# Normalising the input with tokens in columns, its means and deviations fetched through DRAM

## The chip, the cores and the metric

The kernel runs on one core of a Trainium2 chip. The metric is the device time of one execution in microseconds, and the median of several runs is given. A core has five instruction queues that run side by side and meet only through semaphores: TensorE (PE, matrix products into PSUM), VectorE (DVE), ScalarE (ACT), GpSimd (POOL, which works on SBUF only) and SyncE (SP, which here only issues DMAs).

## The reference

Sixteen sequences of 256 tokens with 128 features are normalised, and the normalised input feeds a causal attention with 16 heads of 64 and a gated mixing layer. Both results are added to the input.

```python
xn = _layernorm(x, axis=-1)                      # x: (16, 256, 128), eps 1e-5
# attention
qkv = jnp.einsum('bse,ehd->bshd', xn, qkv_w) + qkv_b
q, k, v = jnp.split(qkv, 3, axis=-1)
logits = jnp.einsum('bqhd,bkhd->bhqk', q, k) / jnp.sqrt(64)
probs = jax.nn.softmax(jnp.where(mask, logits, large_negative), axis=-1)
attn = jnp.einsum('bqhd,hde->bqe', jnp.einsum('bhqk,bkhd->bqhd', probs, v), out_w) + out_b
# mixing with the token before
x_prev = jnp.concatenate([zeros, xn[:, :-1, :]], axis=1)
r = jax.nn.sigmoid((mu_r * xn + (1 - mu_r) * x_prev) @ W_r.T)
k_act = jnp.square(jax.nn.relu((mu_k * xn + (1 - mu_k) * x_prev) @ W_k.T))
out = x + attn + r * (k_act @ W_v.T)
```

## The kernel before

A batch is one sequence. It takes four steps (t = 0 to 3), each of four heads. Three things are in flight in a step: the scores and softmax of this step's heads, the transposes of the probabilities of the step before, and the products with the values of the step before that. Beside these, every step has "side jobs" (`JOBS`), which make the projections for coming steps in two PSUM banks, `ps_side0` and `ps_side1`, in turn. Products of full precision are made as three products of rounded parts, "hi" and "lo", which is why the normalised input is needed as `xnT_hi` and `xnT_lo`, both with features in partitions and tokens in columns (128 x 256).

All weights stay in SBUF. The order of every engine's queue is written out by hand in its `step_work`; there is no planner. A loop runs the four steps for batches 1 to 14; the steps before it (numbers -4 to 3) and after it are written out.

The next batch's input is prepared during the current batch, in these steps:

- SyncE loads `x_in` (tokens in partitions) at t=0, L305. It also stores `y` (L310) and loads `x_res`, the transposed input for the residual (L313), at t=2.
- At t=1 DVE makes the statistics (`bn_stats` L795, `bn_aggr` L801), GpSimd adds eps (L360) and raises to -0.5 (`rstd`, L363), and DVE, late in the step, writes `xn` (L827), still with tokens in partitions.
- At t=2 TensorE transposes `xn` in two 128 x 128 pieces into `ps_side1` (job "xT", L441), after the turns of the probabilities (L506) and ahead of the value products (L547). ACT, as its last work in the step, copies it to `xnT` (L651) and casts it to `xnT_hi` (L652).
- At t=3 DVE's first instruction is `xnT_lo` = `xnT` - `xnT_hi` (L819), ahead of masking the scores and taking their maxima (L741). TensorE's first side job of t=3 projects the next batch's first queries and keys from the two parts. GpSimd makes `x_step` from `xnT` (L372).

GpSimd also normalises the probabilities of two of the four heads (L352), squares the mixing layer's activation (`k_act` L366, `k_act_hi` L368, at t=2) and takes its lower part (`k_act_lo` L386). DVE normalises the other two heads (L758) and copies three of four transposed heads out of PSUM (`probsT`, L767). ACT's `attnT_hi` (L680) and DVE's `attnT_lo` (L770) split the attention result for TensorE's output projection. `x_res`, `xT` and `outT` have features in partitions; the host transposes the input and output.

Of the kernel before, what the change touches and what calls it, by code (L numbers as in the profile page):

```python
# [5 lines left out]
ALU = mybir.AluOpType  # L6
# [31 lines left out]

JOBS = ((("qk", 2), ("qk", 3), ("v", 0), ("v", 1)),
        (("qk", 4), ("qk", 5), ("qk", 6), ("mix_rk",)),  # L40
        (("qk", 7), ("v", 2), ("v", 3), ("xT",)),
        (("qk", 0), ("qk", 1), ("mix_v",)))
AHEAD = {(2, "xT"), (3, "qk")}
KINDS = ("mix_rk", "mix_v", "qk", "v", "xT")


DVE_HEADS = (0, 2, 3)
# [79 lines left out]


def build(nc, x, xT, qkv_w, qkv_b, out_w, out_b, w_r, w_k, w_v, mu_r, mu_k, outT):
    with ExitStack() as ctx:  # L130
        def sb(name, shape, dt=F32):
            return ctx.enter_context(nc.sbuf_tensor(name, shape, dt))
# [27 lines left out]
        var_eps = sb("var_eps", [P, QB])  # L160
        rstd = sb("rstd", [P, QB])
        xn = sb("xn", [P, QB, E])
        xnT = sb("xnT", [E, 1 + TOKENS])
        xnT_hi, xnT_lo = sb("xnT_hi", [E, TOKENS], F32R), sb("xnT_lo", [E, TOKENS], F32R)
        qk = sb("qk", [P, PAIRS, 2 * TOKENS])
# [51 lines left out]
        mean_done = sem("mean_done")  # L217
        var_done = sem("var_done")
        rstd_done = sem("rstd_done")
        xn_done = sem("xn_done")  # L220
        xnT_done = sem("xnT_done")
        xnT_hi_done = sem("xnT_hi_done")
# [32 lines left out]
        out_done = sem("out_done")  # L255
        y_done = sem("y_done")

        side_free = {"xT": xnT_hi_done, "qk": qk_ready, "v": v_ready, "mix_rk": relu_done, "mix_v": gated_done}

        block = ctx.enter_context(nc.Block())  # L260
        CONSTS = 6
# [29 lines left out]
        @block.sync  # L291
        def _(sync):
            def load_weights():
                for n, heads in enumerate(CHUNKS):
                    if n == len(CHUNKS) - 1:
                        sync.dma_start(wo[:], out_w.rearrange("(c p) e -> p c e", p=P)).then_inc(wo_in, 16)
                    sync.dma_start(wqkv[:, heads, :], qkv_w[:, heads, :]).then_inc(qkv_w_in[n], 16)
                sync.dma_start(wr_sb[:], w_r).then_inc(mix_in, 16)
                sync.dma_start(wk_sb[:], w_k).then_inc(mix_in, 16)
                sync.dma_start(wv_sb[:], w_v).then_inc(mix_in, 16)  # L300

            def step_work(s):
                if s.t == 0 and s.batch(1):
                    wait(sync, xn_done, s.count(1, 1))
                    sync.dma_start(x_in[:], rows(s, 1)).then_inc(x_in_loaded, 16)  # L305
                if s.number() == START:
                    load_weights()
                if s.t == 2 and s.batch(-1):
                    wait(sync, y_done, s.count(1, 0))
                    sync.dma_start(outT[:, columns(s, -1)], y[:]).then_inc(y_free, 16)  # L310
                if s.t == 2 and s.batch():

                    sync.dma_start(x_res[:], xT[:, columns(s, 0)]).then_inc(x_res_loaded, 16)  # L313

            run(sync, step_work)
            sync.wait_ge(y_free, 16 * (BATCHES + 1))

        @block.gpsimd
        def _(pool):
# [36 lines left out]
            def step_work(s):  # L356
                norm_head(s.back(1), 3)
                if s.t == 1 and s.batch(1):
                    wait(pool, mean_done, s.count(1, 2))
                    pool.tensor_tensor(var_eps[:], mean_var[:, :, 1], eps[:], ALU.add).then_inc(var_done, 1)  # L360
                    wait(pool, var_done, s.count(1, 2))
                    wait(pool, xn_done, s.count(1, 1))
                    pool.tensor_tensor(rstd[:], var_eps[:], rsqrt_exp[:], ALU.pow).then_inc(rstd_done, 1)  # L363
                if s.t == 2 and s.batch():
                    wait(pool, relu_done, s.count(1, 1))
                    pool.tensor_tensor(k_act[:], k_relu[:], k_relu[:], ALU.mult).then_inc(k_act_done, 1)  # L366
                    if not s.first_batch():
                        pool.tensor_tensor(k_act_hi[:], k_relu[:], k_relu[:], ALU.mult).then_inc(k_act_hi_done, 1)  # L368
                if s.t == 3 and s.batch(1):
                    wait(pool, xnT_done, s.count(1, 2))  # L370
                    wait(pool, mix_done, s.count(1, 1))
                    pool.tensor_tensor(x_step[:], xnT[:, 1:], xnT[:, 0:TOKENS],  # L372
                                       ALU.subtract).then_inc(step_done, 1)
# [38 lines left out]
        def _(pe):  # L412
# [15 lines left out]
            def side_work(s, i):  # L428
# [4 lines left out]
                last, n = s.job_before(i)  # L433
                if last.has_job(n):
                    wait(pe, side_free[JOBS[last.t][n][0]], last.job(n))
                    if s.number() == -1 and JOBS[last.t][n][0] == "xT":
                        pe.wait_ge(xnT_done, 1)
                if kind == "xT":
                    wait(pe, xn_done, s.job(i))
                    for b in range(QB):  # L440
                        mm = pe.transpose(out[:, b * P:(b + 1) * P], xn[:, b, :], ident[:])  # L441
                elif kind == "qk":
                    if s.number() is not None and s.number() < STEPS:
                        pe.wait_ge(weights_split[chunk_of(2 * what[0])], 2)
                    wait(pe, xnT_split, s.count(1, 1 + s.ahead(i)))
# [27 lines left out]
                elif kind == "mix_v":  # L473
# [3 lines left out]
                    else:  # L477
                        wait(pe, k_act_split, s.count(1, 0))
                        mm = split_product(out[:, 0:TOKENS], [w[:] for w in mix_w[2]], (k_act_hi[:], k_act_lo[:]))
                mm.then_inc(side_done[kind], 1)  # L480

            def score_pair(s, j):
                pair = PAIRS_PER * s.t + j
# [78 lines left out]
            def step_work(s):  # L562
# [10 lines left out]
                    turn_head(s, k)  # L573
                side_work(s, 3)
                if s.number() == -2:
                    products_of_zeros(WARM_UP[1])
                pv_work(s)

# [39 lines left out]
        def _(act):  # L618
# [11 lines left out]
            def side_work(s, i):  # L630
# [11 lines left out]
                elif kind == "v" and s.number() != 0:  # L642
# [1 line left out]

                    wait(act, pv_done, s.count(STEPS, 2 * (half + 1) - STEPS))
                    act.copy(v[:, b, half * V_COLS:(half + 1) * V_COLS], out[:]).then_inc(v_ready, 1)
                elif kind == "xT":
                    if not s.first_input():
                        wait(act, mix_done, s.count(1, 1))
                        wait(act, xnT_split, s.count(1, 1))  # L650
                        act.copy(xnT[:, 1:], out[:, 0:TOKENS]).then_inc(xnT_done, 1)  # L651
                    act.copy(xnT_hi[:], out[:, 0:TOKENS]).then_inc(xnT_hi_done, 1)  # L652
                elif kind == "mix_rk":
                    wait(act, gated_done, s.count(1, 0))
                    act.activation(r_tanh[:], out[:, 0:TOKENS], ACT.Tanh, scale=0.5)
                    act.activation(k_relu[:], out[:, TOKENS:2 * TOKENS],
                                   ACT.Relu).then_inc(relu_done, 1)
# [24 lines left out]
            def step_work(s):  # L682
# [14 lines left out]
                copy_head(s, 1)  # L697
                exp_head(s, 3)
                side_work(s, 3)
                if s.number() in (START, -2):  # L700
                    upper_weights(0 if s.number() == START else 1)

# [23 lines left out]
        def _(dve):  # L726
# [52 lines left out]
            def mix_work(s):  # L779
# [12 lines left out]
                if s.t == 1 and s.batch(1):  # L792
# [2 lines left out]
                        last = dve.bn_stats(stats[:, b, :], x_in[:, b, :])  # L795
                    last.then_inc(stats_done, 1)
                    wait(dve, stats_done, s.count(1, 2))
                    wait(dve, xn_done, s.count(1, 1))
                    dve.memset(clear[:, GROUP:GROUP + 1], 0.0)
                    for b in range(QB):  # L800
                        last = dve.bn_aggr(mean_var[:, b, :], stats[:, b, :])  # L801
# [18 lines left out]
                                          ALU.subtract).then_inc(xnT_split, 1)  # L820

            def late_work(s):
                if s.t == 1 and s.batch(1):
                    wait(dve, rstd_done, s.count(1, 2))
                    wait(dve, side_done["xT"], s.count(1, 1))
                    for b in range(QB):
                        last = dve.tensor_scalar(xn[:, b, :], x_in[:, b, :], mean_var[:, b, 0:1], rstd[:, b:b + 1],  # L827
                                                 ALU.subtract, ALU.mult)
# [98 lines left out]
```

## Time and profile before

| | us |
|---|---|
| median of 3 runs | 506.12 (506.07 to 506.39) |
| the profiled execution's own time | 506.1 |
| its span, first to last instruction | 504.3 |
| TensorE busy | 498.5 (99%) |
| VectorE busy | 433.0 (86%) |
| ScalarE busy | 432.2 (86%) |
| GpSimd busy | 227.5 (45%) |

The profile is of one execution. Times in the timelines are microseconds from the span's start. An engine's busy time includes neither semaphore waits nor the issuing of DMAs. Instructions of one engine overlap a little in these records, so that the distance from one start to the next says more about the cost of one than its duration does. A bracket behind a row gives the idle time ahead of the instruction and what ended it.

### The profile page before, as it was taken

How to read it: one execution, taken by the hardware profiler on the slowest of the kernel's cores; microseconds unless marked ns; L12 is line 12 of the kernel's file. 1: busy time of each engine (PE TensorE's matmuls, PEld its weight loads, DVE VectorE, ACT ScalarE, POOL GpSimd, SP SyncE). 2: the span in 40 equal slices, each digit the busy share in tenths (PEclk: the TensorE clock that was granted, in tenths of full speed). 3: DMA queues.
4: the chain of work that ended last, by engine and by line, in shares of the span. 5: the costliest groups of instructions: out<-in, count | busy, mean ns of one | idle time of the engine just before them, and what ended most of it. 6: DMA issues, size and time to landing. Idle time of an engine off the chain costs nothing.

```text
span 504.3 us, 16411 instructions
## 1 busy us (share of the span) xinstructions
PE 498.5 (99%) x4377; PEld 429.4 (85%) x4377; DVE 433.0 (86%) x2266; ACT 432.2 (86%) x1542; POOL 227.5 (45%) x420
## 2 busy tenths in 40 slices
PE   8999999999999999999999999999999999999997
PEld 7878888888888888888888888888888888888886
DVE  5998898898888888898888988988888988988876
ACT  5898898898898988988988988988989889889884
POOL 5774435354453444425444353544524444254441
DMA  6000000101001010010100001010010100100000
GB/s 213 14 2 2 23 10 0 31 0 31 0 0 31 0 31 0 0 31 0 31 0 21 10 0 31 0 31 0 0 31 0 31 0 0 31 0 21 3 22 12
DMA packets 11599, 8.78 MB, mean 17 GB/s; under 512 B 1472, under 2 KB 11072, under 8 KB 11584
## 3 DMA queue, kind: packets, MB, share of 16 engines
q1 hardware_dynamic: 11008, 8.59, 5.6%
q8 instruction: 7, 0.11, 0.1%
q10 hardware_dynamic: 576, 0.01, 0.1%
q14 instruction: 8, 0.07, 0.0%
HBM read 6.50 MB, written 2.10 MB: 17 GB/s over the span
## 4 chain that ended last, share of the span: by engine, by line
PE 96%; DVE 2%; issue 1%; ACT 1%; DMA 0%; POOL 0%; DVEq 0%; ACTq 0%; POOLq 0%
PE ps_side L424 32%; PE ps_head L492 19%; PE ps_attn L547 18%; PE ps_head L506 17%; PE ps_out L424 9%; PE ps_side L441 1%; DMA x_in<-x 0%; PE ps_side L547 0%; ACT qk L640 0%; DVE scores L741 0%; DVE probsT L767 0%; DVE xn L827 0%; DVE probs L758 0%; PE ps_out L537 0%; ACT probs L664 0%
## 5 line engine op out<-in xcount | busy, mean ns | idle before, releaser
L664 ACT ACTIVATE probs<-scores,neg_top 128x128 f32<-128x128 f32 (+1 forms) x512 | 229.5, 453 | 60.5 <-DVE neg_top L741 60.5
L352 POOL TENSOR_TENSOR probs<-probs,inv_total 128x128 f32<-128x128 f32 (+1 forms) x256 | 124.3, 506 | 232.0 <-DVE inv_total L751 232.0
L741 DVE CUSTOM_DVE_ANT_0 scores<-ps_head,mask 128x128 f32<-128x128 f32 (+1 forms) x512 | 156.9, 353 | 33.0 <-issue 32.9
L640 ACT ACTIVATE qk<-ps_side,bias 128x256 f32<-128x256 f32 x256 | 104.6, 460 | 0.7 <-PE ps_side L424 0.7
L767 DVE COPY probsT<-ps_head 128x384 f32<-128x384 f32 x191 | 97.0, 547 | 7.4 <-PE ps_head L506 4.0
L492 PE MATMUL ps_head<-qk 64*128 64x256 f32 (+1 forms) x1024 | 101.1, 337 | 0.6 <-ACT probsT L674 0.3
L664 ACT ACTIVATION_READ_ACCUMULATOR probs<-scores,neg_top 128x1 f32 x512 | 100.0, 195 | 0.0
L492 PEld LDWEIGHTS ps_head<-qk 64*128 64x128 f32 x1024 | 83.3, 187 | 17.6 <-issue 10.8
L547 PE MATMUL ps_attn<-probsT,v 128*64 128x256 f32 x992 | 94.3, 332 | 0.1
L506 PE MATMUL ps_head<-ident,probs 128*128 128x128 f32 x768 | 94.3, 273 | 0.0
L506 PEld LDWEIGHTS ps_head<-ident,probs 128*128 128x128 f32 x768 | 86.6, 141 | 4.5 <-issue 0.2
L547 PEld LDWEIGHTS ps_attn<-probsT,v 128*64 128x64 f32 x992 | 61.4, 136 | 30.9 <-DVE probsT L767 5.7
L758 DVE TENSOR_SCALAR probs<-probs,inv_total 128x128 f32<-128x128 f32 (+1 forms) x256 | 77.0, 343 | 2.9
L424 PE MATMUL ps_side<-xnT_hi,wq_hi 128*128 128x256 f32 x128 | 42.6, 333 | 0.6 <-ACT qk L640 0.5
L741 DVE DVE_READ_ACCUMULATOR2_ANT neg_top<- 128x1 f32 x512 | 42.6, 83 | 0.0
L770 DVE TENSOR_TENSOR attnT_lo<-ps_attn,attnT_hi 128x512 fp32r<-128x512 f32 x62 | 42.5, 686 | 0.0
L751 DVE RECIPROCAL inv_total<-total 128x2 f32<-128x2 f32 x256 | 40.0, 156 | 0.2 <-ACT probs L664 0.2
L680 ACT CAST attnT_hi<-ps_attn 128x512 fp32r<-128x512 f32 x62 | 36.9, 595 | 1.3 <-PE ps_attn L547 1.1
L424 PE MATMUL ps_out<-attnT_hi,wo_hi 128*128 128x256 f32 x128 | 37.9, 296 | 0.0
L424 PE MATMUL ps_side<-xnT_lo,wk_hi 128*128 128x256 f32 x128 | 36.0, 281 | 0.0
L424 PE MATMUL ps_side<-xnT_lo,wq_hi 128*128 128x256 f32 x128 | 36.0, 281 | 0.0
L424 PE MATMUL ps_out<-attnT_hi,wo_lo 128*128 128x256 f32 x128 | 36.0, 281 | 0.0
(115 smaller groups left out, 861.1 us busy)
## 6 DMA issues: line engine op xcount, KB each, us to landing
x_in<-x SPq DMA_DIRECT2D x16, 128.0 KB, 2.1
x_res<-xT SPq DMA_DIRECT2D x16, 128.0 KB, 2.2
outT<-y SPq DMA_DIRECT2D x16, 128.0 KB, 1.8
wqkv<-qkv_w SPq DMA_DIRECT2D x4, 384.0 KB, 6.0
wo<-out_w SPq DMA_DIRECT2D x1, 512.0 KB, 8.6
mix_wr<-w_r SPq DMA_DIRECT2D x1, 64.0 KB, 7.0
mix_wk<-w_k SPq DMA_DIRECT2D x1, 64.0 KB, 6.4
mix_wv<-w_v SPq DMA_DIRECT2D x1, 64.0 KB, 6.1
```

The source lines that it names most:

```text
L352: last = pool.tensor_tensor(block_probs, block_probs, inv_total[:, k, b:b + 1].to_broadcast([P, width]), ALU.mult)
L424: mm = pe.matmul(out, weights[a], acts[b], start=first and n == 0, stop=last and n == len(parts) - 1)
L492: mm = pe.matmul(ps_head[2 * j + n][:, cols], qk[at, pair, b * P:(b + 1) * P], qk[at, pair, TOKENS:TOKENS + (b + 1) * P], start=True, stop ...
L506: mm = pe.transpose(ps_head[k][:, cols], probs[:, u.t % 2, k, cols], ident[:])
L547: mm = pe.matmul(out[at, queries], v[:, b, h * D:(h + 1) * D], probsT[:, u.t % 2, 2 * j + n, cols], start=(b == 0), stop=(b == QB - 1))
L640: last = act.activation(qk[:, p, cols], out[:, cols], ACT.Identity, bias=bias[:, n, p:p + 1])
L664: last = act.activation(probs[:, s.t % 2, k, cols], scores[:, k, cols], ACT.Exp, bias=neg_top[:, k, b:b + 1], scale=-1.0, accum_out=total[ ...
L741: last = dve.tensor_tensor_reduce(scores[:, k, cols], ps_head[k][:, cols], mask[:, cols], -D ** -0.5, HIGHEST, ALU.add, ALU.min, neg_top[: ...
L751: dve.reciprocal(inv_total[:, k, :], total[:, k, :]).then_inc(inv_done, 1)
L758: last = dve.tensor_scalar(block_probs, block_probs, inv_total[:, k, b:b + 1], None, ALU.mult)
L767: dve.tensor_copy(probsT[:, u.t % 2, k, :], ps_head[k][:, 0:CAUSAL]).then_inc(probsT_dve, 1)
L770: dve.tensor_tensor(attnT_lo[:, u.slot(), cols], out, attnT_hi[:, u.slot(), cols].bitcast(F32), ALU.subtract).then_inc(attnT_split, 1)
```

## The change

For every batch but the first, the normalised transposed input is no longer made by transposing. The mean and `rstd` of each token (two numbers for each of 2 x 128 tokens, tokens in partitions) are written to a small DRAM tensor `moments` (2 x 256) by two DMAs at t=1, in runs of one 4-byte number. One DMA reads it back into all 128 partitions as `moments_all` (128 x 2 x 256). The transposed input of the next batch is loaded as `x_next` at t=0. At t=2 GpSimd subtracts the means and multiplies by the deviations, straight into `xnT`. ACT casts `xnT_hi` from `xnT` in SBUF instead of PSUM. The first batch's input goes the old way, through a function of its own, `first_xT`. The load of `x_in` now waits for the statistics instead of for `xn`.

```diff
-        (("qk", 7), ("v", 2), ("v", 3), ("xT",)),
+        (("qk", 7), ("v", 2), ("v", 3)),
...
+    moments = nc.dram_tensor("moments", (2, TOKENS), F32).ap()
...
@@ sync, step_work
                 if s.t == 0 and s.batch(1):
-                    wait(sync, xn_done, s.count(1, 1))
+                    if s.number() == 0:
+                        sync.wait_ge(xn_done, 1)
+                    wait(sync, stats_done, s.count(1, 1))
                     sync.dma_start(x_in[:], rows(s, 1)).then_inc(x_in_loaded, 16)
+                    if not s.first_input():
+                        wait(sync, centred_done, s.count(1, 0))
+                        sync.dma_start(x_next[:], xT[:, columns(s, 1)]).then_inc(x_next_loaded, 16)
+                if s.t == 1 and s.batch(1) and not s.first_input():
+                    wait(sync, rstd_done, s.count(1, 2))
+                    for n, of in enumerate((mean_var[:, :, 0], rstd[:])):
+                        sync.dma_start(moments[n, :].rearrange("(b p) -> p b", p=P), of,
+                                       allow_slow_non_contiguous=True).then_inc(moments_out, 16)
+                    wait(sync, moments_out, s.count(32, 32))
+                    wait(sync, xnT_done, s.count(1, 1))
+                    sync.dma_start(moments_all[:], moments.partition_broadcast(P)).then_inc(moments_in, 16)
...
@@ gpsimd, step_work, between k_act_hi and the normalisation of head 1
-                    wait(pool, xn_done, s.count(1, 1))
+                    wait(pool, moments_out, s.count(32, 0))
                     pool.tensor_tensor(rstd[:], var_eps[:], rsqrt_exp[:], ALU.pow).then_inc(rstd_done, 1)
...
+                if s.t == 2 and s.batch(1) and not s.first_input():
+
+                    wait(pool, x_next_loaded, s.count(16, 16))
+                    wait(pool, moments_in, s.count(16, 16))
+                    pool.tensor_tensor(centred[:], x_next[:], moments_all[:, 0, :],
+                                       ALU.subtract).then_inc(centred_done, 1)
+                    wait(pool, centred_done, s.count(1, 1))
+                    wait(pool, mix_done, s.count(1, 1))
+                    wait(pool, xnT_split, s.count(1, 1))
+                    pool.tensor_tensor(xnT[:, 1:], centred[:], moments_all[:, 1, :], ALU.mult).then_inc(xnT_done, 1)
...
@@ tensor, side_work
-                if kind == "xT":
-                    wait(pe, xn_done, s.job(i))
-                    for b in range(QB):
-                        mm = pe.transpose(out[:, b * P:(b + 1) * P], xn[:, b, :], ident[:])
...
@@ scalar, step_work, last in t=2
-                elif kind == "xT":
-                    if not s.first_input():
-                        wait(act, mix_done, s.count(1, 1))
-                        wait(act, xnT_split, s.count(1, 1))
-                        act.copy(xnT[:, 1:], out[:, 0:TOKENS]).then_inc(xnT_done, 1)
-                    act.copy(xnT_hi[:], out[:, 0:TOKENS]).then_inc(xnT_hi_done, 1)
...
+                if s.t == 2 and s.batch(1):
+                    if s.first_input():
+                        act.wait_ge(first_xT_done, 1)
+                        act.copy(xnT_hi[:], ps_side[1][:, 0:TOKENS]).then_inc(xnT_hi_done, 1)
+                    else:
+
+                        wait(act, side_done["v"], s.count(STEPS, STEPS))
+                        wait(act, xnT_done, s.count(1, 2))
+                        act.copy(xnT_hi[:], xnT[:, 1:]).then_inc(xnT_hi_done, 1)
...
@@ vector, late_work
-                if s.t == 1 and s.batch(1):
+                if s.t == 1 and s.first_input():
                     wait(dve, rstd_done, s.count(1, 2))
-                    wait(dve, side_done["xT"], s.count(1, 1))
```

On TensorE, in the loop at t=2, from the last turned head to the value products. Before:

```order
L506 MATMUL ps_head2<-ident,probs 128x128 x3
L265 REGISTER_ALU
L506 MATMUL ps_head3<-ident,probs 128x128 x3
L265 REGISTER_ALU x2
L441 MATMUL ps_side1<-ident,xn 128x128 x2
L547 MATMUL ps_attn<-probsT,v 64x256 x2
L547 MATMUL ps_attn<-probsT,v 64x128 x2
```

Now:

```order
L543 MATMUL ps_head2<-ident,probs 128x128 x3
L276 REGISTER_ALU
L543 MATMUL ps_head3<-ident,probs 128x128 x3
L584 MATMUL ps_attn<-probsT,v 64x256 x2
L584 MATMUL ps_attn<-probsT,v 64x128 x2
```

The value products follow the turned heads directly; the rest of the step is as it was.

On GpSimd, in the loop at t=2, from head 3 of the step before to the lower part of k_act. Before:

```order
L352 TENSOR_TENSOR probs<-probs,inv_total 128x256
L366 TENSOR_TENSOR k_act<-k_relu 128x256
L368 TENSOR_TENSOR k_act_hi<-k_relu 128x256
L265 REGISTER_ALU
L352 TENSOR_TENSOR probs<-probs,inv_total 128x128
L352 TENSOR_TENSOR probs<-probs,inv_total 128x256
L386 TENSOR_TENSOR k_act_lo<-k_act,k_act_hi 128x256
```

Now:

```order
L376 TENSOR_TENSOR probs<-probs,inv_total 128x256
L390 TENSOR_TENSOR k_act<-k_relu 128x256
L392 TENSOR_TENSOR k_act_hi<-k_relu 128x256
L276 REGISTER_ALU
L397 TENSOR_TENSOR centred<-x_next,moments_all 128x256
L402 TENSOR_TENSOR xnT<-centred,moments_all 128x256
L276 REGISTER_ALU
L376 TENSOR_TENSOR probs<-probs,inv_total 128x128
L376 TENSOR_TENSOR probs<-probs,inv_total 128x256
L420 TENSOR_TENSOR k_act_lo<-k_act,k_act_hi 128x256
```

The two new instructions stand ahead of the normalisation of head 1, which moves behind them with k_act_lo.

On SyncE, the whole body of the loop. Before:

```order
L305 ISA
L305 DMA x_in<-x 128x2x128
L310 ISA
L310 DMA outT<-y 128x256
L313 REGISTER_ALU
L313 DMA x_res<-xT 128x256
```

Now:

```order
L318 ISA
L318 DMA x_in<-x 128x2x128
L321 ISA
L321 DMA x_next<-xT 128x256
L276 REGISTER_ALU
L325 DMA moments<-mean_var 128x2x1
L325 DMA moments<-rstd 128x2x1
L276 ISA
L329 DMA moments_all<-moments 128x512
L334 ISA
L334 DMA outT<-y 128x256
L337 DMA x_res<-xT 128x256
```

The store of y and the load of x_res stand behind the two writes, the wait for them and the broadcast.

## Rows read from the trace of the kernel before

**Rows 1.** The page: busy times, and the chain that ended last by engine.

```profile
PE 498.5 (99%) x4377; PEld 429.4 (85%) x4377; DVE 433.0 (86%) x2266; ACT 432.2 (86%) x1542; POOL 227.5 (45%) x420
...
PE 96%; DVE 2%; issue 1%; ACT 1%; DMA 0%; POOL 0%; DVEq 0%; ACTq 0%; POOLq 0%
```

**Rows 2.** Busy time by stretch, four steps of one batch, the sum row.

```profile
sum 30.60, PE 30.60 PEld 26.36 DVE 26.66 ACT 26.80 POOL 13.56; mean PE 7.65 PEld 6.59 DVE 6.67 ACT 6.70 POOL 3.39
```

**Rows 3.** Timeline of TensorE, t=2 and t=3: start, duration (us), engine, line, instruction.

```profile
180.23 1.47 PE L506 MATMUL ps_head<-ident,probs 128*128 128x128 f32 x12
181.54 0.38 PE L441 MATMUL ps_side<-ident,xn 128*128 128x128 f32 x2
181.85 1.52 PE L547 MATMUL ps_attn<-probsT,v 128*64 128x256 f32 x16
183.30 1.58 PE L492 MATMUL ps_head<-qk 64*128 64x256 f32 x16
...
186.33 0.28 PE L424 MATMUL ps_out<-attnT_hi,wo_hi 128*128 128x256 f32 x1
...
187.39 1.47 PE L506 MATMUL ps_head<-ident,probs 128*128 128x128 f32 x12
188.79 1.52 PE L547 MATMUL ps_attn<-probsT,v 128*64 128x256 f32 x16
```

**Rows 4.** Groups by line and form: count, busy us and mean ns, idle before.

```profile
L827 DVE TENSOR_SCALAR xn<-x_in,mean_var,rstd 128x128 f32<-128x128 f32 x32 | 9.5, 339 | 1.2 <-POOL rstd L363 1.2
...
L651 ACT COPY xnT<-ps_side 128x256 f32<-128x256 f32 x15 | 5.5, 368 | 0.0
```

**Rows 5.** Timelines of ACT (first two) and DVE around the same boundary.

```profile
183.03 0.36 ACT L651 COPY xnT<-ps_side 128x256 f32<-128x256 f32 x1
183.28 0.38 ACT L652 CAST xnT_hi<-ps_side 128x256 fp32r<-128x256 f32 x1
...
179.90 0.55 DVE L758 TENSOR_SCALAR probs<-probs,inv_total 128x128 f32<-128x128 f32 x2
...
180.75 1.68 DVE L767 COPY probsT<-ps_head 128x384 f32<-128x384 f32 x3 [0.23 <-PE ps_head L506]
...
183.69 0.43 DVE L819 TENSOR_TENSOR xnT_lo<-xnT,xnT_hi 128x256 fp32r<-128x256 f32 x1 [0.34 <-ACT xnT_hi L652]
184.28 0.29 DVE L741 CUSTOM_DVE_ANT_0 scores<-ps_head,mask 128x128 f32<-128x128 f32 x1 [0.17 <-issue]
...
185.47 0.69 DVE L770 TENSOR_TENSOR attnT_lo<-ps_attn,attnT_hi 128x512 fp32r<-128x512 f32 x1
```

**Rows 6.** Timeline of GpSimd, from rstd to head 1.

```profile
172.81 0.82 POOL L363 TENSOR_TENSOR rstd<-var_eps,rsqrt_exp 128x2 f32<-128x2 f32 x1
...
179.07 0.62 POOL L368 TENSOR_TENSOR k_act_hi<-k_relu 128x256 fp32r<-128x256 f32 x1
180.60 0.97 POOL L352 TENSOR_TENSOR probs<-probs,inv_total 128x128 f32<-128x128 f32 x2 [0.92 <-DVE inv_total L751]
```

**Rows 7.** Timeline of SyncE's queue, and DMAs: count, KB each, median us to landing.

```profile
183.07 0.36 SPq L310 DMA_DIRECT2D outT<-y  x1
...
x_in<-x SPq DMA_DIRECT2D x16, 128.0 KB, 2.1
...
outT<-y SPq DMA_DIRECT2D x16, 128.0 KB, 1.8
wqkv<-qkv_w SPq DMA_DIRECT2D x4, 384.0 KB, 6.0
...
mu<-mu_k ACTq DMA_DIRECT2D x1, 0.5 KB, 4.6
```

**Rows 8.** Timelines of the first batch: GpSimd, DVE beside it, and TensorE's weight load.

```profile
28.11 2.84 POOL L406 TENSOR_TENSOR wo_lo<-wo,wo_hi 128x256 fp32r<-128x256 f32 x4
...
29.19 1.17 DVE L758 TENSOR_SCALAR probs<-probs,inv_total 128x128 f32<-128x128 f32 x2
...
33.09 0.19 PEld L424 LDWEIGHTS ps_out<-attnT_hi,wo_hi 128*128 128x128 f32 x1 [0.15 <-DVE attnT_lo L770]
```

More of the change, by code:

```diff
@@ L40 @@
         (("qk", 4), ("qk", 5), ("qk", 6), ("mix_rk",)),
-        (("qk", 7), ("v", 2), ("v", 3), ("xT",)),
+        (("qk", 7), ("v", 2), ("v", 3)),
         (("qk", 0), ("qk", 1), ("mix_v",)))
-AHEAD = {(2, "xT"), (3, "qk")}
-KINDS = ("mix_rk", "mix_v", "qk", "v", "xT")
+AHEAD = {(3, "qk")}
+KINDS = ("mix_rk", "mix_v", "qk", "v")
 DVE_HEADS = (0, 2, 3)
@@ L162, in build @@
         xn = sb("xn", [P, QB, E])
+        x_next = sb("x_next", [E, TOKENS])
+        moments_all = sb("moments_all", [E, 2, TOKENS])
+        centred = sb("centred", [E, TOKENS])
         xnT = sb("xnT", [E, 1 + TOKENS])
@@ L219, in build @@
         rstd_done = sem("rstd_done")
+        moments_out = sem("moments_out")
+        moments_in = sem("moments_in")
+        x_next_loaded = sem("x_next_loaded")
+        centred_done = sem("centred_done")
+        first_xT_done = sem("first_xT_done")
         xn_done = sem("xn_done")
@@ L256, in build @@
         y_done = sem("y_done")
-        side_free = {"xT": xnT_hi_done, "qk": qk_ready, "v": v_ready, "mix_rk": relu_done, "mix_v": gated_done}
+        side_free = {"qk": qk_ready, "v": v_ready, "mix_rk": relu_done, "mix_v": gated_done}
         block = ctx.enter_context(nc.Block())
@@ L435, in side_work @@
                     wait(pe, side_free[JOBS[last.t][n][0]], last.job(n))
-                    if s.number() == -1 and JOBS[last.t][n][0] == "xT":
-                        pe.wait_ge(xnT_done, 1)
-                if kind == "xT":
-                    wait(pe, xn_done, s.job(i))
-                    for b in range(QB):
-                        mm = pe.transpose(out[:, b * P:(b + 1) * P], xn[:, b, :], ident[:])
-                elif kind == "qk":
+                elif s.number() == -1 and i == 1:
+                    pe.wait_ge(xnT_done, 1)
+                if kind == "qk":
                     if s.number() is not None and s.number() < STEPS:
@@ L480, in side_work, with first_xT @@
                 mm.then_inc(side_done[kind], 1)
+            def first_xT():
+                pe.wait_ge(xn_done, 1)
+                for b in range(QB):
+                    mm = pe.transpose(ps_side[1][:, b * P:(b + 1) * P], xn[:, b, :], ident[:])
+                mm.then_inc(first_xT_done, 1)
             def score_pair(s, j):
@@ L575, in step_work @@
                 if s.number() == -2:
+                    first_xT()
                     products_of_zeros(WARM_UP[1])
@@ L797, in mix_work @@
                     wait(dve, stats_done, s.count(1, 2))
-                    wait(dve, xn_done, s.count(1, 1))
+                    if not s.first_input():
+                        wait(dve, moments_out, s.count(32, 0))
                     dve.memset(clear[:, GROUP:GROUP + 1], 0.0)
```

## The prediction

> **What bounds the kernel now.** I read the page first, then the per-step busy table, then the timelines of one steady batch on every engine. TensorE is busy for 99% of the span and the chain that ended last lies on it for 96% [rows 1]. Busy matmul time is modelled, so I looked for the holes instead: in the steady batch from 175.80 to 206.40 us the four steps sum to 30.60 us with TensorE busy for all of it, while DVE has 26.66 and ACT 26.80 [rows 2]. Neither of these is slack-rich: each step they wait for the step's own scores and then run almost to its end. So a gap taken out of TensorE's queue should show one to one in the time, as long as DVE and ACT still deliver what the next step needs.
>
> The place is the third step of a batch (t=2). In the TensorE rows [rows 3] the twelve transposes of the probabilities start at 180.23, the two input transposes at 181.54, the value products at 181.85, the next scores at 183.30. The fourth step (t=3) has the same pieces without input transposes: turns at 187.39, value products at 188.79.
>
> **TensorE: the removed transposes.** The two transposes show 0.31 us up to the next work (181.85 - 181.54). But that is not what leaves. With them, turns to value products take 181.85 - 180.23 = 1.62 us; without them, in t=3, 188.79 - 187.39 = 1.40 us, as the change between kinds of matmul is then paid once. The difference is 0.22 us a batch. There are 15 such steps (the ACT copy of xnT, issued only there, counts x15 [rows 4]); the first input keeps its transposes, and its order in the queue. 15 x 0.22 = 3.3 us. The upper bound is 15 x 0.31 = 4.7 us. I take 0.22, since t=3 is this very sequence.
>
> **ACT.** It loses the copy of xnT: 183.28 - 183.03 = 0.25 us of issue [rows 5]. The cast to xnT_hi then stands at 183.03 and reads SBUF instead of PSUM; nothing suggests more than some hundredths for that. It ends at about 183.45 rather than 183.66. But it now waits for GpSimd's xnT. Behind this wait ACT has queued the next attnT_hi and the whole softmax of t=3; DVE's first instruction of t=3 waits for the cast, and TensorE's first projection of the next batch waits for both halves.
>
> **DVE.** At t=1 the two normalising instructions go (0.34 us each [rows 4]), off the path: DVE then waits for the next scores anyway. At t=2 nothing is added, but see the port below.
>
> **The new chain: can xnT be there by 183.03?** rstd starts at 172.81 and takes 0.82 us: done at 173.63 [rows 6]. SyncE then issues two 1 KB writes of single 4-byte numbers. An issue takes 0.36 us [rows 7], two with their register work some 0.8. No 4-byte store is in the trace. The nearest rows: a 128 KB store lands in 1.8 us, a load in 2.1; a load of 128 single numbers took 4.6 us, while 1.5 MB of weights were under way on the same engines. I take 2.1, since steady DMA is nearly idle, and keep 4.6. Second write issued about 174.3, landed 176.4. Then the broadcast load, 256 KB: between the 2.1 of 128 KB and the 6.0 of a 384 KB load in the crowded start; I take 2.6, landed at 179.1. In that time SyncE is blocked, but its next job, the store of y, was issued at 183.07 [rows 7], and the loads of x_res, x_in and x_next come after it; the queue costs nothing. In the first batch the load of x_res moves behind the moments too, and is used only in the next batch's first step.
>
> GpSimd ends k_act_hi at 179.69 [rows 6]. It then has a hole to 180.60, where it waited for DVE. The two new instructions are 128x256 elementwise, like k_act_hi: 0.62 each, 1.3 with the semaphore between. xnT is ready at about 181.0, two microseconds before ACT asks. Cover: the landing may slip to 181.7 before ACT waits at all. The probability normalisation behind moves from 180.60 to about 181.0 and k_act_lo with it to 182.7; their readers on TensorE come in t=3, from 186.8 on. So the two DMAs and GpSimd's 1.3 us a batch are hidden, 0 us.
>
> **DVE and GpSimd at the same time.** In the new order the subtraction runs at about 179.7 to 180.3, where DVE normalises head 0 (179.90, 0.55 us [rows 5]); before, GpSimd was idle there. That such pairs hurt is in the trace: in the first batch the same DVE pair takes 1.17 us beside four GpSimd subtractions [rows 8], 0.62 more. DVE's idle pieces from there to the next scores are 0.23 (before the probsT copies), 0.34 (before xnT_lo) and 0.17 (before the scores) [rows 5]. The scores come 0.22 earlier now, which leaves 0.52. After that, attnT_lo ends at 186.16 and TensorE asks for it at 186.33 [rows 3, 5]: 0.17 more. DVE may lose 0.69 before TensorE waits. 0.62 fits, barely: cost 0, upper bound below.
>
> The Trainium skill, page "SBUF — State Buffer", section "Who interferes with whom", states that GpSimd and DVE share a port pair that whoever issues first holds for its whole instruction, when DVE runs a two-port mode or has two SBUF inputs. Row group 8 agrees in direction. By that rule taken to its end, both new instructions stand in front of DVE's pair, which is the second rival.
>
> **Sum.** 504.3 span plus 1.8 around it is the profiled run's 506.1, equal to the median 506.12. 506.1 - 3.3 = **502.8 us**. Beginning (first input, weights) and drain are unchanged: in the first batch the wo_lo splits on GpSimd move back by some 1.3 us at most and end by 32.3, before TensorE's use at 33.1 [rows 8].
>
> **Rivals.**
> (1) The moments come late; this is the one that ends slower. Place: the landing of the broadcast. ACT waits from a landing past 181.7; TensorE's loss equals its 0.22 gain when xnT_lo ends 0.4 later than the scores allow, which is a landing at 182.2, 8.6 us after rstd. Beyond that each microsecond costs 15. Against: my estimate is 5.5 us for both. For: a dependent pair of DMAs is nowhere in the trace, 4-byte stores neither. With the crowded rows, 4.6 and 6.0: 174.3 + 4.6 + 0.1 + 6.0 = 185.0, 2.8 too late, 506.1 + 42 = 548 us. One microsecond too late gives 521.
> (2) The port. If both new instructions block DVE's pair, it starts at 181.0 instead of 179.90, 1.1 later; over the 0.69 that is 0.41 on TensorE, against 0.22 won: +0.19 x 15, 509 us. If it loses 0.9, the gain is just gone. Midway 504.5. For: rows 8. Against: there, with GpSimd working back to back, the pair lost 0.62, about one instruction and not two.
> (3) The freed time isn't TensorE's to give: some other wait, such as the 0.17 before attnT_lo in other steps, takes it up. 506.1. Against: those waits run from the step's own scores, which move along.
> (4) The change of kinds costs nothing here and all 0.31 goes: 501.4.
>
> **Chances.** Forecast (502.2 to 503.4) 0.66; (4) 0.05; (2) 0.13, of which 0.08 still faster, 0.03 even and 0.02 slower; (1) 0.09; (3) 0.07. About 0.2%, 1.0 us, is what a measurement of this kernel can tell from no change. Faster by more: 0.66 + 0.05 + 0.08 = 0.79. Within: 0.03 + 0.07 = 0.10. Slower: 0.09 + 0.02 = 0.11. The range, 501.4 to 504.9, holds the forecast, (4) and the milder half of (2), 0.79; it leaves out (1), (3) and the rest of (2).
>
> **What the profile after would show.** Right: value products 1.40 us after the turns in t=2; a steady batch of 30.4 us; moments_all landing before 180; ACT with no wait for GpSimd before xnT_hi. Rival 1: ACT idle before xnT_hi, released by GpSimd, and GpSimd idle before centred, released by a DMA. Rival 2: DVE's probs pair at t=2 over 0.9 us and TensorE waiting for attnT_lo or scores at t=3. Rival 3: the gap closes at t=2 and opens as a new wait elsewhere in the batch. What would make me wrong altogether is a 4-byte store several times slower than any row here.

## The result, and the profile after

| | before | changed |
|---|---|---|
| median, us | 506.35 (6 runs) | 619.8 (6 runs, 618.8 to 624.4) |
| ratio | 1 | 1.2265, 95% interval 1.2223 to 1.2307 |
| span of the profiled execution | 504.3 | 618.1 |

The kernel became slower by 113 us, where 502.8 us had been forecast and 504.9 was the end of the range. The forecast was 'faster'; slower had been given a chance of 0.11.

The page after, busy times and the chain that ended last by engine, and then four of its waits, those that the new path makes (who waited, line, for whom: us in total, times, longest):

```profile
PE 523.1 (85%) x4347; PEld 453.0 (73%) x4347; DVE 431.4 (70%) x2236; ACT 434.1 (70%) x1527; POOL 250.5 (41%) x450
...
DMA 32%; PE 26%; DVE 20%; issue 12%; POOL 7%; ACT 1%; SPq 1%; DVEq 1%; POOLq 0%; ACTq 0%
...
POOL centred L397 <- DMA moments_all<-moments: 122.3, 15, 8.7
DVE xnT_lo L861 <- ACT xnT_hi L740: 89.2, 15, 7.0
ACT xnT_hi L740 <- POOL xnT L402: 88.5, 15, 6.8
PE ps_side L458 <- DVE xnT_lo L861: 86.7, 15, 6.5
```

Against [rows 1], the chain has left TensorE for the DMAs, and the waits form one line: the landing of the moments, GpSimd, ACT, DVE, TensorE, each 15 times. The timeline of SyncE's queue, GpSimd and TensorE in one steady batch:

```profile
211.34 0.75 POOL L387 TENSOR_TENSOR rstd<-var_eps,rsqrt_exp 128x2 f32<-128x2 f32 x1 [0.16 <-POOL var_eps L384]
...
212.11 0.38 SPq L325 DMA_DIRECT2D moments<-mean_var  x1
212.54 0.46 SPq L325 DMA_DIRECT2D moments<-rstd  x1
220.67 0.33 SPq L329 DMA_DIRECT2D moments_all<-moments  x1
...
225.96 0.72 POOL L397 TENSOR_TENSOR centred<-x_next,moments_all 128x256 f32<-128x256 f32 x1 [7.96 <-DMA moments_all<-moments]
...
218.53 1.47 PE L543 MATMUL ps_head<-ident,probs 128*128 128x128 f32 x12
219.94 1.52 PE L584 MATMUL ps_attn<-probsT,v 128*64 128x256 f32 x16
221.39 1.58 PE L529 MATMUL ps_head<-qk 64*128 64x256 f32 x16
...
228.75 0.58 PE L458 MATMUL ps_side<-xnT_hi,wq_hi 128*128 128x256 f32 x1 [5.79 <-DVE xnT_lo L861]
...
233.08 1.47 PE L543 MATMUL ps_head<-ident,probs 128*128 128x128 f32 x12
```

rstd ends at 212.09, the broadcast is in at 225.96: 13.9 us (13.7 to 14.6 over the 15 batches) for what the prediction gave 5.5. From the second store's issue to the broadcast's own it is 8.1 us (the stores), from there 5.3 until GpSimd starts. The turns and value products at t=2 are 1.41 us apart, as against 1.62 in [rows 3]: the 0.2 us are won. Then t=3 takes 233.08 - 221.39 = 11.69 us from scores to turns, where [rows 3] have 187.39 - 183.30 = 4.09.

Of these 7.60 us, 5.79 are the wait. The rest, 1.81, is the clock. The busy table for t=3 (stretch, length, busy times by engine, granted clock, DMA share, GB/s) shows it at 0.76 of full on average and at 0.50 in the microsecond after the wait, where it is 1.00 in the stretch behind it:

```profile
221.40:235.90 14.50, 8.71 (x67) 7.84 (x65) 7.64 (x39) 6.60 (x24) 5.76 (x10) 0.76 0.23 54
...
229.00:230.00 1.00, 1.00 (x6) 1.00 (x7) 1.00 (x9) 0.70 (x3) 0.87 (x3) 0.50 0.00 0
...
235.90:248.90 13.00, 13.00 (x114) 11.40 (x113) 11.15 (x64) 10.62 (x37) 5.31 (x8) 1.00 0.00 0
```

TensorE came out of its 5.8 us without work at 1.2 instead of 2.4 GHz. Its busy time grew from 498.5 to 523.1 us although 15 x 0.22 us of work had left it, which is (24.6 + 3.3) / 15 = 1.9 us a batch. 15 x (7.60 - 0.21) = 111 of the 113 us.

### The profile page after: what moved, and what is told of

It reads as the page before. It is cut to its first block, busy times and chain, and to the rows that moved or that the text cites. A ratio compares the mean times of both kernels' runs of the same rounds, so it can differ in the third digit from the quotient of the medians.

```text
span 618.1 us, 16465 instructions
## 1 busy us (share of the span) xinstructions
PE 523.1 (85%) x4347; PEld 453.0 (73%) x4347; DVE 431.4 (70%) x2236; ACT 434.1 (70%) x1527; POOL 250.5 (41%) x450
## 2 busy tenths in 40 slices
DMA packets 24079, 14.72 MB, mean 24 GB/s; under 512 B 10112, under 2 KB 21632, under 8 KB 24064
## 4 chain that ended last, share of the span: by engine, by line
DMA 32%; PE 26%; DVE 20%; issue 12%; POOL 7%; ACT 1%; SPq 1%; DVEq 1%; POOLq 0%; ACTq 0%
DMA moments<-rstd 19%; DMA moments_all<-moments 12%; PE ps_side L458 10%; DVE scores L782 6%; PE ps_head L543 5%; PE ps_attn L584 4%; PE ps_out L458 3%; PE ps_head L529 3%; DVE probsT L808 3%; DVE neg_top L782 2%; DVE x_mix L830 2%; POOL rstd L387 2%; DVE xnT_lo L861 2%; POOL xnT L402 2%; POOL centred L397 2%
## 5 line engine op out<-in xcount | busy, mean ns | idle before, releaser
L458 PE MATMUL ps_side<-xnT_hi,wq_hi 128*128 128x256 f32 x128 | 47.5, 371 | 87.2 <-DVE xnT_lo L861 86.7
L458 PEld LDWEIGHTS ps_side<-xnT_hi,wq_hi 128*128 128x128 f32 x128 | 27.6, 216 | 96.1 <-DVE xnT_lo L861 83.2
L543 PE MATMUL ps_head<-ident,probs 128*128 128x128 f32 x768 | 96.4, 276 | 0.0
L543 PEld LDWEIGHTS ps_head<-ident,probs 128*128 128x128 f32 x768 | 88.8, 143 | 4.5 <-issue 0.2
L861 DVE TENSOR_TENSOR xnT_lo<-xnT,xnT_hi 128x256 fp32r<-128x256 f32 x15 | 11.0, 732 | 89.2 <-ACT xnT_hi L740 89.2
L740 ACT CAST xnT_hi<-xnT 128x256 fp32r<-128x256 f32 x15 | 6.1, 405 | 88.5 <-POOL xnT L402 88.5
L397 POOL TENSOR_TENSOR centred<-x_next,moments_all 128x256 f32<-128x256 f32 x15 | 10.9, 724 | 122.3 <-DMA moments_all<-moments 122.3
L458 PE MATMUL ps_out<-attnT_hi,wo_hi 128*128 128x256 f32 x128 | 40.7, 318 | 0.0
```

The source lines that it names most:

```text
L458: mm = pe.matmul(out, weights[a], acts[b], start=first and n == 0, stop=last and n == len(parts) - 1)
L543: mm = pe.transpose(ps_head[k][:, cols], probs[:, u.t % 2, k, cols], ident[:])
```

## The experiments

The question was what makes a 2 KB round trip take 13.9 us: the number of 4-byte runs, their places, a fixed price of a store, or the reading back, and whether the rest of the prediction would have held.

**No wait for the stores.**

```diff
-                    wait(sync, moments_out, s.count(32, 32))
...
-                    sync.dma_start(moments_all[:], moments.partition_broadcast(P)).then_inc(moments_in, 16)
+                    sync.dma_start(moments_all[:], x[0:4, :].rearrange("(n t) e -> n (t e)", n=2).partition_broadcast(P)).then_inc(moments_in, 16)
```

> The two stores of the moments are still issued, but nothing waits for them: the wait ahead of the broadcast is gone and the broadcast reads 512 fixed numbers of the input x instead of the stored moments, so the normalised input is not the reference's from the second batch on. All other work is that of the changed kernel. Theory A (the whole loss is the time until the stores report landed, 8.0 us in the trace after; the rest of my forecast holds): the broadcast lands about 6.3 us after rstd (1.2 of issues, 5.1 landing), under the 8.6 that break even, TensorE waits for nothing new and the time is 502.8 us, 502 to 504.5. Rival B (the stores hold up the DMA queue itself, so that the broadcast behind them lands as late as before): 600 to 620 us. Rival C (the two GpSimd instructions beside DVE cost the gain): 505 to 509 us.

Measured: 611.6 us (ratio 1.2089, 1.2068 to 1.2109). The broadcast needs nothing of the stores, is issued 0.5 us after them, and its median time to landing is 12.6 us:

```profile
moments_all<-x SPq DMA_DIRECT2D x15, 256.0 KB, 12.6
```

Theory A fell: it isn't the waiting that costs. A later DMA of the same queue comes in about when it did before; the stores hold it up (rival B). Whether a DMA of another engine's queue would be held up too was not tried.

**The broadcast from a fixed source**, the wait kept (only the second edit above).

> As the changed kernel, wait for the stores kept, but the broadcast reads 512 fixed numbers of the input x instead of the stored moments, so the normalised input is not the reference's from the second batch on. Theory A1 (a broadcast is slow by its shape, 128 readers of the same 2 KB): it lands after 5.1 us as before, time 620 us. Rival A2 (it is slow because it reads what was just written): it lands after 2.6 us, the time falls by 15 x 2.5 to about 582 us.

Measured: 619.8 us (ratio 1.2241), the landing 5.0 us:

```profile
moments_all<-x SPq DMA_DIRECT2D x15, 256.0 KB, 5.0
```

Reading what was just written isn't why the broadcast takes 5 us here.

**One store instead of two**, the broadcast from the fixed source.

```diff
-                    for n, of in enumerate((mean_var[:, :, 0], rstd[:])):
-                        sync.dma_start(moments[n, :].rearrange("(b p) -> p b", p=P), of,
...
+                    sync.dma_start(moments[1, :].rearrange("(b p) -> p b", p=P), rstd[:],
...
```

> As e2_fixed_source, but the store of the means is left out: one store of 256 single numbers instead of two. Theory A3 (the time to landing goes by the number of 4-byte runs): the wait after the issue falls from 8.0 to about 4.3 us, the time by 15 x 3.7 to 564 us against e2_fixed_source's 620. Rival A4 (a fixed time per wait on a DRAM store, whatever it carries): 8.0 falls by the 0.4 of the issue alone, about 614 us.

Measured: 611.1 us (1.2069, 1.2045 to 1.2093). In SyncE's queue the next issue comes 8.2 us after the only store (in fourteen of fifteen batches 7.8 to 8.6, once 10.4):

```profile
96.98 0.38 SPq L324 DMA_DIRECT2D moments<-rstd  x1
105.20 0.34 SPq L328 DMA_DIRECT2D moments_all<-x  x1
134.52 0.38 SPq L324 DMA_DIRECT2D moments<-rstd  x1
142.73 0.34 SPq L328 DMA_DIRECT2D moments_all<-x  x1
```

Half the runs take as long: A3, a price by the total number, fell. A4's 614 was nearer, but it holds a fixed price for any store, which the next run refutes.

**The numbers 512 bytes apart.** The same two stores, 2 x 256 runs of 4 bytes, the broadcast from the fixed source.

```diff
-    moments = nc.dram_tensor("moments", (2, TOKENS), F32).ap()
+    moments = nc.dram_tensor("moments", (2, TOKENS, 128), F32).ap()
...
-                        sync.dma_start(moments[n, :].rearrange("(b p) -> p b", p=P), of,
+                        sync.dma_start(moments[n, :, 0].rearrange("(b p) -> p b", p=P), of,
...
```

> As e2_fixed_source, two stores of 256 single 4-byte numbers each, but the numbers land 512 bytes apart in DRAM instead of side by side. Rival A5 (neighbouring 4-byte writes from several DMA engines meet in the same piece of DRAM and wait for one another): the landing falls from 8.0 towards 2.1 us and the time to about 530 us. Theory A3 (price by the number of runs, wherever they go): 8.0 us and 620 us, unchanged.

Measured: **503.1 us** (0.9937, 0.9917 to 0.9957), faster than the kernel before by 0.6%. The whole run's DMA packets (24079, 10112 of them under 512 bytes, both as in the changed kernel), times to landing, and the two starts on TensorE at t=2:

```profile
DMA packets 24079, 14.72 MB, mean 29 GB/s; under 512 B 10112, under 2 KB 21632, under 8 KB 24064
...
moments_all<-x SPq DMA_DIRECT2D x15, 256.0 KB, 3.1
...
moments<-mean_var SPq DMA_DIRECT2D x15, 1.0 KB, 1.6
moments<-rstd SPq DMA_DIRECT2D x15, 1.0 KB, 1.6
...
179.59 1.47 PE L543 MATMUL ps_head<-ident,probs 128*128 128x128 f32 x12
...
181.00 1.52 PE L584 MATMUL ps_attn<-probsT,v 128*64 128x256 f32 x16
```

Against the run with the fixed source only the addresses differ. The stores land in 1.6 us, the broadcast in 3.1, and the forecast's other steps can be read off: 1.41 us, and the time of 503. The expectation had been 530, since it counted 2.1 us and the slow broadcast. Rival A5 stands as far as it speaks of nearness: small writes are slow when they are neighbours. How they come to delay one another isn't shown. The broadcast, issued once the stores have landed, also takes 3.1 instead of 5.0 us.

**How near is near.** The same edit with 16, 4 and 2 numbers instead of 128 in the last dimension: 64, 16 and 8 bytes apart.

> As e4_far_apart (fixed source for the broadcast, wait for the stores kept, so the normalised input is not the reference's from the second batch on), but the 4-byte numbers lie 64 bytes apart instead of 512. If the pieces in which writes meet are 64 bytes or smaller: 503 us as at 512 bytes. If they are larger (256 or 512 bytes): the wait stays at several us and the time between 510 and 620 us.

> As e4_far_apart (fixed source for the broadcast, wait kept, normalised input not the reference's from the second batch on), the 4-byte numbers 16 bytes apart, so that four share 64 bytes. If the delay comes with the number of writes that meet in 64 bytes: the two stores land after 1.6 to 4 us, between e9's 1.6 (one in 64 bytes) and the 8 to 10 of sixteen, time 503 to 505 us. If any meeting at all costs the whole: 8 us and 600 to 620 us.

> As e10_16_bytes_apart, the numbers 8 bytes apart, eight to 64 bytes. By the number that meet: landing 4 to 6 us, broadcast in about 2 us past the 8.6 that break even at most, time 503 to 530 us. If 16 bytes apart was free and 4 bytes costs everything, this shows on which side of 8 the step lies.

| bytes apart | numbers of one store that share 64 bytes | landing of the store of means, us | landing of the rstd store, us | time, us |
|---|---|---|---|---|
| 512 | 1 | 1.6 | 1.6 | 503.1 |
| 64 | 1 | 1.6 | 1.6 | 503.5 |
| 16 | 4 | 1.6 | 2.6 | 503.5 (one run) |
| 8 | 8 | 2.5 | 3.2 | 510.05 (one run) |
| 4 | 16 | not in the view | about 8.1, until SyncE's next issue | 619.8 |

The landings of the rstd store at 64, 16 and 8 bytes:

```profile
moments<-rstd SPq DMA_DIRECT2D x15, 1.0 KB, 1.6
```

```profile
moments<-rstd SPq DMA_DIRECT2D x15, 1.0 KB, 2.6
```

```profile
moments<-rstd SPq DMA_DIRECT2D x15, 1.0 KB, 3.2
```

The delay grows with how many meet, and more than in proportion from 8 to 16. At 16 bytes only the second store, issued 0.4 us behind the first, is late. At 8 bytes 4 to 6 us had been expected and 3.2 came out, so most of the delay appears only between 8 and 4 bytes. The Trainium skill, page "DMA: Bandwidth & Descriptors", section "Specifications", gives 512 bytes as the least transfer for full rate, with a read-modify-write below. That agrees with a price for small writes, but smallness alone did not show here: single numbers 64 bytes apart landed as fast (1.6 us) as the 128 KB store of [rows 7] (1.8). That each write has to read and rewrite a piece its neighbours also want would explain the table; the runs show the dependence on distance, not the mechanism.

The run at 8 bytes is also the one that shows the port. Its broadcast came in 6.8 to 8.4 us after rstd (7.3 in the batch below), before the 8.6 that the prediction held to break even, and still it was slower than before. Timeline of GpSimd and DVE at t=2, TensorE's weight load in t=3, and the waits for attnT_lo in this run and, last, in the run at 16 bytes:

```profile
175.89 0.75 POOL L387 TENSOR_TENSOR rstd<-var_eps,rsqrt_exp 128x2 f32<-128x2 f32 x1 [0.16 <-POOL var_eps L384]
...
183.93 0.73 POOL L397 TENSOR_TENSOR centred<-x_next,moments_all 128x256 f32<-128x256 f32 x1 [1.36 <-DMA moments_all<-x]
...
185.68 0.90 DVE L799 TENSOR_SCALAR probs<-probs,inv_total 128x128 f32<-128x128 f32 x2
186.50 0.94 DVE L861 TENSOR_TENSOR xnT_lo<-xnT,xnT_hi 128x256 fp32r<-128x256 f32 x1
...
185.43 1.00 POOL L376 TENSOR_TENSOR probs<-probs,inv_total 128x128 f32<-128x128 f32 x2
186.39 0.77 POOL L420 TENSOR_TENSOR k_act_lo<-k_act,k_act_hi 128x256 fp32r<-128x256 f32 x1
...
189.30 0.19 PEld L458 LDWEIGHTS ps_out<-attnT_hi,wo_hi 128*128 128x128 f32 x1 [0.32 <-DVE attnT_lo L811]
...
PEld ps_out L458 <- DVE attnT_lo L811: 7.0, 27, 1.1
...
PEld ps_out L458 <- DVE attnT_lo L811: 2.8, 16, 0.3
```

The late xnT pushed GpSimd's normalisation and k_act_lo onto DVE's last two instructions: 0.90 instead of 0.55, and xnT_lo 0.94 instead of the 0.43 of [rows 5]. TensorE then waited 0.32 for attnT_lo. Over the whole run these waits are 4.2 us longer than at 16 bytes, of the 6.5 us between the two times. Going by SyncE's stores, the loop's batches are of 30.38 to 30.49 us at 16 bytes, where the broadcast came in up to 6.8 us after rstd. At 8 bytes they are of 30.57 to 30.64 us after a landing at 6.9 to 7.0, and of 30.61 to 31.23 after a later one. With 30.60 before, the change stops paying near 7 us, before lateness alone would end it.

**The same, computing everything: a packed store.** rstd is written over the variance, and one DMA stores mean and rstd of a partition's two tokens as 16 bytes side by side.

```diff
-    moments = nc.dram_tensor("moments", (2, TOKENS), F32).ap()
+    moments = nc.dram_tensor("moments", (P, 2 * QB), F32).ap()
...
-                    for n, of in enumerate((mean_var[:, :, 0], rstd[:])):
...
+                    sync.dma_start(moments, mean_var[:].rearrange("p b n -> p (b n)")).then_inc(moments_out, 16)
...
+                        pool.tensor_tensor(mean_var[:, :, 1], var_eps[:], rsqrt_exp[:], ALU.pow).then_inc(rstd_done, 1)
...
+                return flat.rearrange("e (p b n) -> e n b p", b=QB, n=2)[:, n]
```

> The whole computation, with the store packed: rstd is written over the variance, so that mean and rstd of a partition's two tokens are 16 bytes side by side, and one DMA stores them, 128 runs of 16 bytes instead of 2 x 256 runs of 4; GpSimd reads the broadcast with a stride. Theory A5 (neighbouring small writes wait for one another in DRAM): four runs instead of sixteen share 64 bytes, so the excess over 1.6 us, 8 to 9 us with 4-byte runs, falls to about 2 to 3; broadcast in at 0.5 + 4 + 3.1 = 7.6 us after rstd, under the 8.6 that break even, and the time is that of e4_far_apart, 503 us (502.5 to 504.5), so faster than the kernel before. Rival A6 (any run below some size pays the same as 4 bytes as soon as neighbours are written too): landing 8 us or more, 600 to 620 us.

Measured: **503.4 us** (5 runs; 0.9936, 0.9923 to 0.9950). Landings, and one steady batch of 30.40 us with TensorE busy throughout (columns as in the busy table above):

```profile
moments_all<-moments SPq DMA_DIRECT2D x15, 256.0 KB, 3.9
...
moments<-mean_var SPq DMA_DIRECT2D x15, 2.0 KB, 1.4
...
175.57:205.97 30.40, 30.40 (x271) 26.18 (x269) 26.66 (x139) 26.59 (x96) 15.34 (x26) 1.00 0.10 26
```

This is the changed kernel as it was meant, and beats both kernels. The store landed faster than expected (1.4, not 4): four runs of 16 bytes in 64 cost nothing, where four runs of 4 bytes cost 1.0 in the second of two stores. The broadcast takes 3.9 us here and 3.1 with the fixed source; what the 0.8 are (the data just written, or their place) was not tried, and they are hidden.

**An earlier start.** From batch 1 on, statistics, rstd and stores move from t=1 to t=0; once with the 4-byte stores, once packed.

```diff
-                if s.t == 1 and s.batch(1):
+                if s.t == (1 if s.first_batch() else 0) and s.batch(1):
                     wait(pool, mean_done, s.count(1, 2))
...
+                if s.t == 0 and not s.first_batch():
+                    statistics(s)
...
```

> The whole computation, 4-byte stores as in the changed kernel, but the chain begins a step earlier: from batch 1 on DVE makes the statistics at the head of t=0 (in the hole before the scores) instead of t=1, GpSimd's rstd and the stores follow there. It begins about 10 us earlier, so its 13.9 us end some 5 us before the 8.6 us mark of the old place. If only the lateness costs: TensorE waits only in the first batch (which keeps the old place, loss about 7 us), time 502.8 + 7 = 510 us, 508 to 512. If the held-up DMA queue costs by itself (stores of y, loads of x_in behind it), more: 520 us and up.

> The whole computation with both edits: packed store of e5_packed and early statistics of e7_early. If e5_packed's chain is just in time or a little late, this takes what is left: 502.5 to 503.5 us. If DVE's statistics at the head of t=0 push the first maxima of that step (0.7 us into a hole of 0.9), up to 0.2 x 15 = 3 us more, 506 us.

Measured: 520.8 us (1.0281, 1.0262 to 1.0300) with the 4-byte stores, 503.25 us (0.9938, 0.9924 to 0.9951) packed. Packed, there is nothing left to gain. With the clashing stores the start a step earlier takes back 99 of the 113 us, so lateness was most of the loss; but 10 us more remain than lateness in the first batch explains. It isn't what had been expected of the queue, as y's store and x_in's load land after 1.8 and 2.3 us. Batches are of 30.39 us, then several of 31.4 to 34; in those TensorE and ACT stand still for 1 to 2 us in t=1, until about the moment when the stores have landed (SyncE's next issue):

```profile
202.93 0.46 SPq L325 DMA_DIRECT2D moments<-rstd  x1
...
211.40 0.33 SPq L329 DMA_DIRECT2D moments_all<-moments  x1
...
211.43 0.19 PEld L458 LDWEIGHTS ps_side<-xnT_hi,wq_hi 128*128 128x128 f32 x1 [1.04 <-ACT qk L678]
...
210.54 0.84 ACT L678 ACTIVATE qk<-ps_side,bias 128x256 f32<-128x256 f32 x2 [1.12 <-PE ps_side L458]
```

**The stores alone, added to the kernel before.**

```diff
+                if s.t == 1 and s.batch(1) and not s.first_input():
+                    wait(sync, rstd_done, s.count(1, 2))
+                    for n, of in enumerate((mean_var[:, :, 0], rstd[:])):
+                        sync.dma_start(moments[n, :].rearrange("(b p) -> p b", p=P), of,
+                                       allow_slow_non_contiguous=True).then_inc(moments_out, 16)
...
```

> The kernel before, transposes and all, with only the two stores of the moments added at t=1 (2 x 256 runs of 4 bytes side by side). No step of the computation reads them; only the next batch's statistics and rstd wait until they are out. If the clashing writes cost nothing but the lateness of whoever waits for them: 506.4 us as before, within 1 us, and SyncE's later loads, issued 9 us behind, land in 2.1 us as before. If they disturb more than the waiters (e7_early took 520.8 where lateness explains 510, with stalls of about 1 us on TensorE at t=1 in some batches, while the stores were under way): 510 to 520 us, with TensorE or ACT idle by issue in t=1.

Measured: 510.2 us (1.0077, 1.0060 to 1.0094). Nobody reads the stores, and they still cost 3.9 us. Later loads land after 2.2 us, as expected. The loss isn't spread over the batches: by SyncE's queue most are of 30.6 us, but three of 32.96, 31.21 and 31.07. In the longest DVE stands still once, at t=2 and not in t=1 as expected, and the profile names no engine of the core that released it ("remote"):

```profile
51.96 0.37 SPq L311 DMA_DIRECT2D moments<-mean_var  x1
...
84.92 0.38 SPq L311 DMA_DIRECT2D moments<-mean_var  x1
...
62.13 1.49 DVE L775 COPY probsT<-ps_head 128x384 f32<-128x384 f32 x3 [3.44 <-remote]
```

So the clash reaches work that never waits for these DMAs. What it holds up there stays open. The loading of instructions is one candidate. The DMA queues tell against it for the early start with 4-byte stores: from 190 to 335 us, where its longest batches lie, the only queue with packets is the one of SyncE's DMAs (first line). From 52 to 62 us of the run above, around DVE's stall, there is one packet of instructions (second line), so here it isn't ruled out:

```profile
q1 hardware_dynamic: 6816, 3.68, 12.1%
...
q8 instruction: 1, 0.02, 1.9%
```

**128 separate rows instead of one row 128 times**, the stores 512 bytes apart.

```diff
...
+                    sync.dma_start(moments_all[:], x[0:4 * P, :].rearrange("(p n t) e -> p n (t e)", n=2, t=2)).then_inc(moments_in, 16)
```

> As e4_far_apart, but the 256 KB that fill moments_all are 128 different rows of 2 KB of x instead of one row read 128 times (so the normalised input is not the reference's). If the 3.1 us of e4_far_apart's broadcast come from all readers wanting the same 2 KB: it lands after 2.6 us. If they come from the size: 3.1 again. The time is 503 us either way, since both are hidden.

Measured: 504.0 us (one run), landing 2.6 us:

```profile
moments_all<-x SPq DMA_DIRECT2D x15, 256.0 KB, 2.6
```

2.6 us is what the prediction had put, from loads of other sizes; that all readers want the same 2 KB costs 0.5 more. About 5 us appear only behind clashing stores (5.1, 5.0, 5.1 and 4.9 in the four runs that wait for them).

## Why the prediction was wrong, point by point

- **What bounds the kernel, and what the transposes cost TensorE**: right. 1.41 us where 1.40 was read from t=3, a steady batch of 30.40, and 503.1 and 503.4 us, against 502.8, in the two kinds of kernel where the stores don't clash. The lower price of 0.22, not 0.31, was the right one.
- **Second write landed at 176.4**: this is the step that failed. The prediction put 2.1 us (and 4.6 as its end) for a 4-byte store; it measured 8.1. It looked for the nearest rows by size and by direction, and took the load of 128 single numbers as the worst. But these stores put their numbers side by side in DRAM. No row of before had that, and the bound was taken from rows which lack what costs: the same stores with their numbers 64 bytes apart take 1.6. The prediction's last sentence names such a store as what would make it wrong altogether, without a price for it.
- **Broadcast 2.6 us**: 5.1 in the changed kernel, 3.1 with far stores. This is the second mis-sized term; 2.0 us of the miss come with the clashing stores, 0.5 from all partitions reading one row.
- **The rival "moments come late"**: the mechanism is the measured one, link by link. Its chance of 0.09 was low for a term that no row showed and whose failure costs 15 us per microsecond. Its price fell short too: 5.3 us beyond 8.6 give 80 of the 113 us; the clock, which nothing in the prediction counted, gives 1.8 us a batch, 27; the port about 0.3 a batch at xnT_lo (0.73 in place of 0.43), 5.
- **Break even at 8.6 us**: too late. By the batches of the run at 8 bytes it lies near 7, as the instructions that GpSimd does later meet DVE's.
- **DVE and GpSimd at the same time**: cost 0 was right in the place foreseen, where up to 0.62 had been feared. With far stores DVE's pair took 0.83 beside the subtraction instead of 0.55, within the allowance of 0.69, and TensorE waited for nothing new. In the packed kernel, where GpSimd's two instructions read with a stride and take 0.86 and 1.01, the pair took 0.95, over the 0.9 that rival 2 names, but the batch was still of 30.40 us. The rule of the Trainium skill, "SBUF — State Buffer", "Who interferes with whom", told of the danger correctly; it bit at the other place, behind the late xnT. The rows of the overlap in the place foreseen, with far stores and, last, packed:

```profile
179.01 0.74 POOL L397 TENSOR_TENSOR centred<-x_next,moments_all 128x256 f32<-128x256 f32 x1
...
179.27 0.83 DVE L799 TENSOR_SCALAR probs<-probs,inv_total 128x128 f32<-128x128 f32 x2
...
179.67 0.95 DVE L804 TENSOR_SCALAR probs<-probs,inv_total 128x128 f32<-128x128 f32 x2
```

- **GpSimd's two instructions at 0.62 each**: 0.72 and 0.73. The nearest row was k_act_hi, which reads one tensor; k_act_lo, which reads two, takes 0.73 in the profile before and would have given it.
- **SyncE's queue costs nothing**: the order was harmless, but a DMA issued behind the stores lands late with them (12.6 us).

## What to carry to other kernels

The same 1 KB in the same number of runs landed after 1.6 or after about 8 us, by where its runs went: keep single numbers from different partitions out of the same 64 bytes of DRAM, by packing what one partition holds into a run of 16 bytes or by leaving room between them. Where the sum hangs on an operation that no row shows, ask what about it is new (here: neighbours), give its rival a chance that fits the ignorance, and price the second cost of a stall too: here TensorE's clock stood at 1.2 GHz after 5.8 us of waiting, which added 1.8 us to each.

## What had not been expected of the hardware

- 256 stores of 4 bytes side by side in DRAM are reported landed after about 8 us; 64 bytes apart, after 1.6. One such store takes as long (8.2) as two in a row (8.1 after the second's issue).
- They hold up a later, unrelated DMA of the same queue (12.6 us instead of 3.1) and, with no reader at all, cost the kernel before 3.9 us, with stalls of engines that don't wait for them.
- A broadcast of 2 KB to 128 partitions lands 0.5 us later than 128 different rows (3.1 against 2.6), and takes about 5 us when clashing stores have only just landed.
- After 5.8 us without work the granted clock of TensorE was 0.50 (1.2 GHz), and averaged 0.76 over the stretch of 14.5 us around the wait.
